# Products of probabilities with values, issued for two steps at once in an attention kernel

## The diff under test

The constant lags stay. Before, every step issued ST, S, (MT), and one half of a PV unit. Now an even step issues ST and S and no PV, and an odd step issues S, (MT), ST, and then both halves of the PV unit. All instructions, waits and buffers are the same ones; the lists of the other engines are unchanged.

```diff
             for s in range(STEPS + PV_LAG + 1):
-                if 0 <= s - ST_LAG < STEPS:
+                n = s - PV_LAG
+                if n % 2 and 0 <= s - ST_LAG < STEPS:
                     scores_t(s - ST_LAG)
                 if s < STEPS:
                     scores(s)
...
                     last.then_inc(w_tr, 1)
-                n = s - PV_LAG
-                if n > 0:
-                    times_v(n - 1 + n % 2, 1 - n % 2)
+                if n % 2 == 0 and 0 <= s - ST_LAG < STEPS:
+                    scores_t(s - ST_LAG)
+                if n > 0 and n % 2 == 0:
+                    for part in range(2):
+                        times_v(n - 1, part)
```

## What the kernel has to compute

```python
x = x + attn(layernorm(x))     # x: 1 x 2048 x 512
x = x + ffn(layernorm(x))      # ternary activations times ternary weights plus a variation

def attn(h):                   # 16 heads of 32, window of 256 tokens
    q, k, v = split(h @ Wqkv); q, k = rope(rmsnorm(q)), rope(rmsnorm(k))
    scores = einsum('bqhd,bkhd->bhqk', q, k) / sqrt(32)
    scores = where((q_idx >= k_idx) & (q_idx - k_idx <= 255), scores, -inf)
    probs = softmax(scores)
    return einsum('bhqk,bkhd->bqhd', probs, v) @ Wo
```

## The kernel as it stood

| what | value |
|---|---|
| median of three runs | 579.16 us (573.98 to 582.9) |
| the profiled execution's own time | 577.38 us |
| span of its trace, first to last instruction | 575.6 us |
| mean granted clock of TensorE, share of full speed | 0.92 |

### Profiler output for the unedited kernel

One profiled execution on the slowest core, in us unless ns is written; L12 is line 12 of the kernel. 1 busy time (PEld: TensorE's weight loads), 2 busy tenths in 40 slices (PEclk: granted clock), 3 DMA queues, 4 the chain that ended last, 5 costly groups with the idle time before them and its releaser, 6 DMA issues.

```text
span 575.6 us, 10469 instructions
## 1 busy us (share of the span) xinstructions
PE 484.5 (84%) x3648; PEld 342.3 (59%) x3648; DVE 383.3 (67%) x808; ACT 211.7 (37%) x464; POOL 226.7 (39%) x351
## 2 busy tenths in 40 slices
PE   1797997997998428879987799697996998878997
PEld 1585886786876215446654466464663656656775
DVE  4788478577377728556858688485874810897894
ACT  2342333233133204445543355343552571322121
POOL 1165388387396104233432244232442472423000
PEclk9998999998999759889997799887997999797999
DMA  8520466553548579684464535643454104302423
GB/s 284 194 73 2 160 205 222 179 177 122 190 151 225 196 195 256 202 211 148 135 182 104 179 102 155 175 130 97 132 147 103 59 21 126 97 19 74 149 91 129
DMA packets 42777, 83.42 MB, mean 145 GB/s; under 512 B 6803, under 2 KB 13747, under 8 KB 42471
## 3 DMA queue, kind: packets, MB, share of 16 engines
q1 hardware_dynamic: 42725, 82.75, 46.9%
HBM read 48.12 MB, written 30.15 MB: 136 GB/s over the span
## 4 chain that ended last, share of the span: by engine, by line
PE 42%; DMA 22%; DVE 13%; SPq 8%; issue 6%; POOL 6%; ACT 3%; DVEq 0%; ACTq 0%; POOLq 0%
PE psum L647 12%; DMA region_w<-max_rows 11%; PE psum L611 9%; PE psum L514 6%; PE psum L582 5%; PE psum L500 4%; DMA region_m<-in_x 4%; PE psum L720 2%; SPq L305 2%; SPq L418 2%; DMA qk_scr<-region_t 2%; POOL normed L942 2%; DVE region_o L1034 2%; DMA rec_bc<-rec_scr 2%; DVE v L1253 1%
## 5 line engine op out<-in xcount | busy, mean ns | idle before, releaser
L838 ACT ACTIVATE region_m<-psum 128x384 f32<-128x384 f32 (+2 forms) x256 | 106.5, 468 | 145.2 <-PE psum L611 145.2
L969 POOL TENSOR_SCALAR_AFFINE_SELECT region_m<-region_m 128x256 f32<-128x256 f32 x128 | 52.1, 407 | 176.7 <-ACT region_m L838 176.4
L647 PE MATMUL psum<-region_m,v 128*32 128x128 f32 (+1 forms) x992 | 114.7, 339 | 0.0
L647 PE MATMUL psum<-region_m,ones 128*32 128x128 f32 (+1 forms) x992 | 114.7, 339 | 0.0
L611 PE MATMUL psum<-region_w 128*128 128x384 f32 (+2 forms) x256 | 82.3, 404 | 29.6 <-DMA region_w<-max_rows 29.6
L500 PE MATMUL psum<-region_t,region_w 128*128 128x512 f32 x384 | 93.7, 401 | 1.4 <-ACT region_t L752 1.4
L1127 DVE COPY_PREDICATED psum<-mask,psum 128x256 f32<-128x256 uint32 x128 | 54.4, 425 | 50.8 <-PE psum L582 35.0
L582 PE MATMUL psum<-region_w 128*128 128x384 f32 (+2 forms) x256 | 72.1, 368 | 18.3 <-DMA region_w<-qk_scr 15.4
L611 PEld LDWEIGHTS psum<-region_w 128*128 128x128 f32 x256 | 41.7, 202 | 72.2 <-issue 39.9
L500 PEld LDWEIGHTS psum<-region_t,region_w 128*128 128x128 f32 x384 | 72.4, 191 | 18.2 <-ACT region_t L752 1.8
L1141 DVE TENSOR_REDUCE neg_max<-psum 128x2 f32<-128x512 f32 x112 | 76.7, 684 | 2.5
(11 more groups left out here) (88 smaller groups left out, 548.3 us busy)
## 6 DMA issues: line engine op xcount, KB each, us to landing
region_w<-qk_scr SPq DMA_DIRECT2D x60, 384.0 KB, 4.8
qk_scr<-half_h SPq DMA_DIRECT2D x56, 256.0 KB
region_m<-in_x SPq DMA_DIRECT2D x32, 256.0 KB, 4.0
qk_scr<-normed SPq DMA_DIRECT2D x28, 256.0 KB
region_o<-normed SPq DMA_DIRECT2D x64, 64.0 KB
rec_bc<-rec_scr SPq DMA_DIRECT2D x8, 512.0 KB
out<-normed SPq DMA_DIRECT2D x16, 256.0 KB, 2.0
qk_scr<-region_t SPq DMA_DIRECT2D x8, 256.0 KB
```

What stands on the lines that cost most here:

```text
L647: last = nc.tensor.matmul(psum[32 * r:32 * r + 32, BANK_O + c % 2, at:at + P * width], w, probs, start=start, stop=stop, tile_position=(0, ...
L838: nc.scalar.activation(prob[:, n % NPT, e, 0:cols], psum[:, BANK_ST + e, 0:cols], ACT.Exp, scale=SCALE).then_inc(expd, 1)
L969: nc.gpsimd.affine_select(out=near, in_=near, compare_op=ALU.is_ge, fill=0.0, base=0, pattern=[[0, 2], [1, P]], channel_multiplier=-1).the ...
```

## On the chip

Change in run time: -1.0%.

The changed kernel takes 573.19 us (median of 20 runs, 565.13 to 582.07), the kernel before 576.42 us (20 runs, 571.46 to 582.9). The ratio is 0.9898, 95% interval 0.9856 to 0.994: about 1% faster. Forecast were 578 us and no change; the time lies in the range, but that is luck: the gain has another cause than any term of the sum. The profiled execution of the changed kernel took 573.68 us (span 571.8, mean granted clock 0.919), against 577.38 (575.6, 0.92) before.

The account below looks back on a forecast made before the run. PE was taken as busiest, its pace counting only outside stretches ending in stops set by SP, DMA and DVE. Terms -3.0 + 3.0 + 0.75 = +0.75 on 577.38 gave 578 us, no change; range 568 to 589.

Parts of the forecast that it names:

- A price of a width change, and what is late next: Attention step pairs: a width-change round costs 0.35 us, but odd ST waits for ACT's exponentials; pair 3.27 instead of 3.37.
- rival A: Attention: ST does not wait for the exponentials, so pairs are 0.35 us shorter; 568 us, chance 0.13.
- the signs named: Trace signs: pairs 3.2 to 3.3 us, some 60 ST waits for ACT, six to eight stops for the maxima remaining.
- The body: Some 25 full-clock pairs where PE's pace counts: 0.16 us gained each, less a quarter for DVE, so 3.0 us won.
- The tail: Ten steps after the last scores: five pairs take 3.27 instead of 2.66 us, so 3.0 us lost.
- S behind the divide: Steps 53, 85, 117: S, now first, waits for DVE after its divide, 0.75 us later; stays once, 0.75 us lost.
- After each stop the clock is down for some 5 us: After PE's attention stops: granted clock read as 0.59 of full speed from 305.3 to 310.5.
- what the change does at the stops: Seven stops at an odd ST: half a PV moves behind, S, MT and a saved width change offset it; costed at nothing.
- B: Attention: every width change pays and stops shrink, all 64 pairs gain 0.35 us; 555 us, chance 0.05.
- C: Attention: DVE sets the pace, a pair's second S waits for maxima; slower, 588 us, chance 0.16.
- Or a lower granted clock between the stops, which nothing here counts in: Attention between stops: named as a sign that the forecast is wrong; no size in the sum.

Follow-up runs that it names:

- PV pair alone: Kernel before with both PV halves moved to the odd step, ST still ahead of S at every step: 584.15 us against 575.21.
- half the exponentials: Changed kernel with the old order from step 128 on, ACT taking exponentials of only the first half of the columns: 568.54 us against 574.32 before.
- Tail apart: Changed kernel with the old order from step 128 on, where no scores are left: 570.1 us against 575.21 before; again, 570.7 against 574.08.
- S first alone: Kernel before with S and MT ahead of ST at odd steps, PV halves at their own steps: 571.01 us against 575.21.
- before, kept busy: Kernel before with ten unused products of constants ahead of ST at steps 61 and 93: 570.4 us against 574.32.
- kept busy at the first stops: Changed kernel, old order from step 128 on, plus 24 unused products of constants ahead of S at steps 53, 85, 117: 572.1 us against 574.32 before.
- changed kernel, again: The changed kernel run once more, nothing altered: 570.61 us against 574.08 for the kernel before, ratio 0.9838.

## Afterwards

### Why the prediction was right or wrong

**A price of a width change, and what is late next: right.** 3.27 us a pair and PV at T + 1.84 were forecast, 3.27 and T + 1.83 are in the trace. "PV pair alone" and "half the exponentials" move the same wait the other ways and give 3.63 and 3.03. So rival A falls: ST does wait, and of the 0.35 for a round of width changes the exponentials take three quarters. The Trainium skill, in "TensorEngine Tiling (Array Packing)", Key Properties, says that a change of the tiling mode drains TensorE. The pair of 3.03, with one round less and no such wait, agrees with that. Of the signs named, the pairs of 3.2 to 3.3 came; a wait of ST for ACT stands in the list only 7 times and not some 60, because it hides in longer rows, and four stops for the maxima are left on PE (7.8 us), not six to eight.

**The body: right in kind, sized too high.** -3.0 us stood in the sum for 25 pairs; 21 plain pairs went from 70.8 to 68.9, 0.09 each, so 2.3 us for 25.

**The tail: right.** +3.0 forecast, +2.3 between steps 128 and 137 and +0.7 from there to the last PV, 3.0 in all. "Tail apart" takes it away.

**S behind the divide: right in kind.** +0.75 forecast, to stay at step 117 alone. S does end the first stops now. All stretches to the stops together changed by -1.0 and +0.8 us in two executions: as forecast, what is saved or lost in them is mostly waited away. Steps 108 to 120, with no second stop behind them, took 27.8 us before and 28.2 and 28.3 after. Two readings behind the term are off without changing it: DVE starts its divide at 304.27 and doesn't come out of it there, and 296.96 + 8.31 is 305.27.

**The failed step: "After each stop the clock is down for some 5 us".** I read it in the earlier trace rows (0.59 there is a mean over 0.50, up to 309.60, and 1.00) and then held it fixed, and cost what the change does at the stops at nothing. Behind the second stops the clock stayed at full speed: -5.0 us in six steps, in all five traces of the changed kernel, "S first alone" and "tail apart", against the one trace of the kernel before. It is the largest term of the change that the table shows. "S first alone" has it without the paired products, "before, kept busy" gets it without the order, and with the old order at the three first stops the gain is gone. That leaves the title's pairing of products at about nothing: 0.09 us a pair, given back in the tail. But the order doesn't ensure the clock: "half the exponentials" and "kept busy at the first stops" have S first too and lost the clock there. That the time came out within the range is luck: the terms it had are small and nearly cancel, and the one that moved the time was not in it.

**The sum again**, by the table: plain -1.9, to the stops -1.0 or +0.8, behind -5.0 or -4.9, 117-120 -1.0, tail +2.3, and +0.7 behind step 137: -5.9 and -4.0, against -5.9 by the first ratio and -3.2 by the medians. Steps 10-34 are 4.0 and 4.4 us shorter in both executions of the changed kernel but only 0.5 and 0.3 in those of "tail apart", which has the same list there, so I don't count them as the change's. This is a choice: with them the time from the ST of step 10 to that of step 137 is 10.6 and 9.2 us shorter in the two traces. In these steps the granted clock was 0.91 and 0.93 on average in the changed kernel and 0.83 and 0.85 in "tail apart", with one and the same list, so which clock comes behind a stop also differs from execution to execution.

**The other rivals.** B (every width change pays, stops shrink) had one half right: the second stops did shrink, but the pairs did not win 0.35, and 555 us was far off. C (DVE takes over) falls: 20.8 of the 23.3 us that S waits for maxima lie in the three first stops. "Or a lower granted clock between the stops, which nothing here counts in" was the right place to look, with the wrong sign.

**Open.** What decides that the clock stays is not the length of the stop alone. At second stops it fell to 0.50 behind 1.61 and 1.90 us ("PV pair alone") and 2.14 and 2.84 ("half the exponentials"); it stayed at 1.00 behind 2.62 and 2.52 ("S first alone"), 2.57 (changed kernel, again) and 3.17 ("tail apart"). Why the changed order keeps it is not shown by any run.

### What to carry to other kernels

When a saved cost is credited, price what is queued next: a single buffer between two engines took three quarters of the saved width change here, and all of it and more where the work between was gone. A stop that looks like waiting time anyway can still cost twice, by the clock behind it, so a reorder that moves a stop is to be judged by the granted clock in windows behind it, and in more than one execution. Products of constants in a stop that can't be avoided paid here where no later stop for the same DMA took the gain back.

### What the runs showed of the hardware

- The granted clock behind a stop of PE has two levels here, 1.00 and 0.50 (values between are means over both), and which one came differed between orders of the same work. Two such stretches make 5.0 us of 576; 20 idle products bought them back.
- Executions of one and the same program differ by some 2%, the longer ones mostly at a lower mean granted clock: of the kernel before, 568.56 us at 0.934 and 578.56 at 0.923.
- A matmul that waited for ACT inside a pair of matmuls stood in no list of waits in the changed kernel's pairs with scores, only in a longer row (0.70 for two of ST in place of 0.62). Absence from the list of waits was no evidence against the wait.
